# Gated slot attention: slot states made apart, the key state unturned, and the slot logits made turned for two chunks at once

**Profiler page.** How to read it: one execution, slowest core, us unless ns; L and a number is a source line. 1 busy time by engine, 2 the same in 40 slices (tenths; PEclk the granted TensorE clock), 3 DMA queues, 4 the chain that set the end, 5 groups by cost and what they waited for, 6 DMA issues and landing times.

```text
span 1359.8 us, 24123 instructions
## 1 busy us (share of the span) xinstructions
PE 1337.5 (98%) x9476; PEld 1152.1 (85%) x9476; DVE 1049.4 (77%) x1854; ACT 387.6 (29%) x791; POOL 473.4 (35%) x405
## 2 busy tenths in 40 slices
PE   7999999999999999999999999999999999999998
PEld 6788888888888888888888888888888888888776
DVE  6977777788887777778887777778788777778787
ACT  4322222224222221223331222124232122212356
POOL 3322332325332233235433223324523332324355
PEclk9999999999999999999999999999999999999999
DMA  6222313334432332343333323333433232333443
GB/s 225 78 78 79 109 55 94 115 119 148 124 88 66 104 94 79 86 155 114 128 109 94 81 83 94 97 117 106 148 113 90 79 94 70 109 86 101 125 136 120
DMA packets 117758, 142.34 MB, mean 105 GB/s; under 512 B 13072, under 2 KB 70032, under 8 KB 115472
## 3 DMA queue, kind: packets, MB, share of 16 engines
q1 hardware_dynamic: 115056, 136.11, 33.5%
q10 hardware_dynamic: 2592, 4.72, 0.9%
HBM read 90.70 MB, written 50.07 MB: 104 GB/s over the span
## 4 chain that ended last, share of the span: by engine, by line
PE 91%; DVE 4%; issue 1%; DMA 1%; SPq 1%; POOL 1%; ACT 0%; POOLq 0%; DVEq 0%; ACTq 0%
PE bank_kg L1076 14%; PE bank_t L1076 13%; PE bank_qv L1076 13%; PE bank_kg L1094 5%; PE bank_a L1128 5%; PE bank_qv L1094 4%; PE bank_kg L1097 4%; PE bank_qv L1097 4%; PE bank_qv L1096 4%; PE bank_kg L1096 4%; PE bank_wo L1372 4%; PE bank_c L1336 3%; PE bank_wo L1349 3%; PE bank_wo L1250 3%; PE bank_wo L1353 2%
## 5 line engine op out<-in xcount | busy, mean ns | idle before, releaser
L569 POOL TENSOR_TENSOR rms<-var,minus_half 128x4 f32<-128x4 f32 x64 | 65.9, 1030 | 490.6 <-DVE var L1051 490.6
L735 ACT ACTIVATE prob<-prob 128x256 f32<-128x256 f32 x64 | 26.7, 418 | 619.3 <-DVE prob L1011 619.3
L1076 PE MATMUL bank_t<-wo_hi,oT 128*128 128x512 f32 x496 | 170.4, 404 | 0.0
L1094 PE MATMUL bank_kg<-hs_hi,w_hi 128*128 128x256 f32 x496 | 145.5, 293 | 0.0
L1094 PE MATMUL bank_qv<-hs_hi,w_hi 128*128 128x256 f32 x496 | 140.2, 283 | 0.0
L513 POOL TENSOR_TENSOR qT<-rope_a,rope_b 128x512 f32<-128x512 f32 x64 | 83.8, 1309 | 161.1 <-DVE rope_b L820 161.1
L1097 PE MATMUL bank_kg<-hs_hi,w_lo 128*128 128x256 f32 x496 | 138.7, 280 | 0.0
L1096 PE MATMUL bank_qv<-hs_lo,w_hi 128*128 128x256 f32 x496 | 138.6, 279 | 0.0
L1097 PE MATMUL bank_qv<-hs_hi,w_lo 128*128 128x256 f32 x496 | 138.6, 279 | 0.0
L1096 PE MATMUL bank_kg<-hs_lo,w_hi 128*128 128x256 f32 x496 | 138.5, 279 | 0.0
L519 POOL TENSOR_TENSOR kT<-rope_a,rope_b 128x512 f32<-128x512 f32 x64 | 83.2, 1299 | 129.0 <-DVE rope_b L820 129.0
(11 more groups left out here) (232 smaller groups left out, 3352.2 us busy)
## 6 DMA issues: line engine op xcount, KB each, us to landing
w_raw<-w_groups SPq DMA_DIRECT2D x16, 1024.0 KB, 7.2
x_scratch<-part SPq DMA_DIRECT2D x64, 256.0 KB, 2.0
hs_raw<-hs_cols SPq DMA_DIRECT2D x63, 256.0 KB, 3.6
o_scratch<-o_turning SPq DMA_DIRECT2D x252, 64.0 KB, 1.8
o_turning<-o_scratch SPq DMA_DIRECT2D x63, 256.0 KB, 3.0
k_scratch<-k_blocks SPq DMA_DIRECT2D x192, 64.0 KB, 1.8
kv<-k_scratch SPq DMA_DIRECT2D x48, 256.0 KB, 2.8
part<-x_scratch SPq DMA_DIRECT2D x48, 256.0 KB, 3.3
```

The costliest lines, as they stand in the source:

```text
L569: pool.tensor_tensor(rms[:, :], var[:, :], minus_half[:, :], ALU.pow).then_inc(rms_made, 1)
L1076: mm = pe.matmul(dst, x, y, start=start and n == 0, stop=stop and n == 2, **kw)
L1094: pe.matmul(out_cols, w_hi[m][:, w_cols], hi, start=k == 0 and x == 0, stop=False, skip_group_check=True)
```

**Starting point.**

| | before |
|---|---|
| time, median of 3 runs (lowest to highest) | 1362.6 us (1359.6 to 1363.8) |
| the profiled execution: time, span | 1361.65 us, 1359.8 us |
| TensorE matmul busy | 1337.5 us (98%) |
| VectorE busy | 1049.4 us (77%) |
| ScalarE busy | 387.6 us (29%) |
| GpSimd busy | 473.4 us (35%) |
| share of TensorE in the chain that ended last | 91% |
| granted TensorE clock | 0.999 |

**Computes.**

```python
s = clip(hs @ Ws1.T @ Ws2.T + bs2, -32, 32)          # per head: T x 64
z = cumlogsumexp(s, axis=time); es = exp(s); enz = exp(-z)
A  = tril(q @ k.T) * DK**-0.5                        # q, k with rotary embedding
ok = enz * (A @ es);  qv = softmax(ok)
W2 = tril((qv * enz) @ es.T)
o  = W2 @ v
o_g = rmsnorm(o) * g_norm_weight * silu(g);  attn = o_g @ Wo.T
x = layernorm(x + attn);  out = layernorm(x + x @ (w * scale).T + bias)
```

**Patch.** The turned slot logits are made directly: a product with `ws2_part` as the fixed operand and two chunks of `u_all` as 256 moving columns gives s^T for two chunks, in every second step; VectorE clips it and ScalarE takes the exponential, where before e^s was turned by TensorE and copied. S1 and S2 are made apart: S2 with v moving (128 columns), now in the first half of the step; S1 with k as the fixed operand and e^s moving (64 columns), so that it comes out as it is used and is not turned. For that ScalarE copies k from where the DMA lands it (`k_landing`) into whole rows per head (`k_rows`). The states' PSUM halves, the copies of ScalarE and the semaphores follow. Some of GpSimd's weight work now waits for the cumulative sum of the step, and the row of the feed-forward scale is loaded into `hs_raw[0]`.

```diff
-        esT = [sb(f"esT{s}", H) for s in range(2)]
+        esT = [sb(f"esT{s}", 2 * H) for s in range(2)]
         enzT = sb("enzT", H)
...
-
-
-        esT_acc = bank_e[:, 0:H]
+        s1_acc, s2_acc = bank_c[:, 0:H], bank_c[:, H:2 * H]
+
+
...
-        def both_of(slot, h):
-            return kv[slot].rearrange("p (e a h x) -> p h e a x", e=2, a=4, x=32)[:, h, :, :, :]
+        k_landing, k_rows = kv[0][:, 0:F], kv[1][:, 0:F]
         def v_of(slot, h):
-            return both_of(slot, h)[:, 1, :, :]
+            return kv[slot].rearrange("p (e a h x) -> p h e a x", e=2, a=4, x=32)[:, h, 1, :, :]
...
+        def esT_of(n, r):
+            buffer, e = pair_of(n)
+            at = 2 * P * r + P * e
+            return esT[buffer][:, at:at + P]
...
             def load_k(n, slot):
                 sp.wait_ge(k_blocks_out, 64 * n)
-                sp.dma_start(kv[slot][:, 0:F], k_dram).then_inc(k_in, 16)
+                if n > 1:
+                    sp.wait_ge(k_rows_made, n - 1)
+                sp.dma_start(k_landing, k_dram).then_inc(k_in, 16)
...
-            def low_part(m, n, made):
+            def low_part(m, n, made, sums):
+                pool.wait_ge(cumsT_made, 2 * sums)
                 pool.wait_ge(w_hi_made, n)
                 for k in range(KT):
...
+            def exp_sT(pair):
+                turned = esT[pair % 2][:, :]
+                act.wait_ge(sT_clipped, pair + 1)
+                act.activation(turned, turned, ACT.Exp).then_inc(esT_made, 1)
...
                     round_oT()
+                if has_state(c):
+                    act.wait_ge(k_in, 16 * carried(u, c))
+                    copy(k_rows.rearrange("p (h a x) -> p h a x", a=4, x=32),
+                         k_landing.rearrange("p (a h x) -> p h a x", a=4, x=32)).then_inc(k_rows_made, 1)
                 if last and c == 2:
                     w_split(WV, next_raw_in(WV, g))
                 if left == 1:
@@ -757,20 +772,19 @@
                     rows(FIRST, 1, 1, x_row[1], x1[1])
                 if c % 2 and i + 4 <= STEPS:
                     hs_split(i + 4)
+                if left and c % 2:
+                    exp_sT((n - 1) // 2)
                 if left:
                     act.wait_ge(g_mm, n)
                     act.activation(gate[(c + 1) % 2][:, :], bank_kg[:, :], ACT.Tanh, scale=0.5).then_inc(th_made, 1)
-                    from_bank(esT[(c + 1) % 2][:, :], esT_acc, esT_mm, n, esT_made)
                 if c < 3:
                     round_oT()
                 if last and c == 2:
                     w_split(WG, next_raw_in(WG, g))
                 if has_state(c):
-                    act.wait_ge(states_mm, carried(u, c))
-                    copy(state_of(states, 0), state_of(bank_c, 0)).then_inc(k_states_made, 1)
+                    from_bank(s1[:, :], s1_acc, states_mm, carried(u, c), s1_made)
                     act.wait_ge(w2_mm, i)
-                    copy(state_of(states, 1), state_of(bank_c, 1)).then_inc(states_made, 1)
-                    from_bank(s1[:, :], s1_acc, s1_mm, carried(u, c), s1_made)
+                    copy(states[:, 0:H], s2_acc).then_inc(states_made, 1)
...
+            def clip_turned(pair):
+                dve.wait_ge(sT_mm, pair + 1)
+                dve.tensor_scalar(esT[pair % 2][:, :], bank_e[:, :], CLAMP, -CLAMP, ALU.min, ALU.max
+                                  ).then_inc(sT_clipped, 1)
...
             def sum_es(slot, n, first):
-                dve.wait_ge(esT_made, n)
+                dve.wait_ge(esT_made, (n - 1) // 2 + 1)
                 if first and n == 1:
                     dve.wait_ge(ones_set, 1)
                 for r in range(2):
                     initial = 0.0 if first else cumsT[1 - slot][:, P * r + P - 1:P * r + P]
                     cols = slice(P * r, P * r + P)
-                    dve.tensor_tensor_scan(cumsT[slot][:, cols], ones[:, :], esT_acc[:, cols], initial, ALU.mult, ALU.add
+                    dve.tensor_tensor_scan(cumsT[slot][:, cols], ones[:, :], esT_of(n, r), initial, ALU.mult, ALU.add
                                            ).then_inc(cumsT_made, 1)
...
                                          ).then_inc(eps_scaled, 1)
+                if left and c % 2:
+                    clip_turned((n - 1) // 2)
...
-            def turn_es(slot, n):
-                pe.wait_ge(es_made, n)
-                if n > 1:
-                    pe.wait_ge(cumsT_made, 2 * (n - 1))
+            def turned_logits(n, g):
+
+                pair, _ = half_of(n)
+                if pair:
+                    pe.wait_ge(sT_clipped, pair)
+                at = P * ((n - 1) % CHUNKS)
                 for r in range(2):
-                    mm = pe.transpose(esT_acc[:, P * r:P * r + P], es[slot][:, P * r:P * r + P], ident)
-                mm.then_inc(esT_mm, 1)
+                    mm = pe.matmul(bank_e[:, 2 * P * r:2 * P * r + 2 * P], ws2_part[:, g * H + P * r:g * H + P * r + P],
+                                   u_all[:, at:at + 2 * P], start=True, stop=True)
+                mm.then_inc(sT_mm, 1)
             def s2_of(h):
-                at = 2 * P * (h // 2) + P
+                at = P * (h // 2)
                 return states[64 * (h % 2):64 * (h % 2) + 64, at:at + P]
+
+            def s2_acc_of(h):
+                at = P * (h // 2)
+                return s2_acc[64 * (h % 2):64 * (h % 2) + 64, at:at + P]
...
                         mm = pe.matmul(okT_of(h), s1[:, M * h:M * h + M], head_of(qT, i, h), start=False, stop=True,
                                        skip_group_check=True)
                 mm.then_inc(okT_mm, 1)
+                if has_state(c):
+                    if i == 1:
+                        pe.wait_ge(v_made, 2)
+                    for h in range(HG):
+                        pe.matmul(s2_acc_of(h).rearrange("m (a x) -> m a x", x=32), es[now][:, M * h:M * h + M],
+                                  v_of(now, h), start=c == 0 and h < 2, stop=True, skip_group_check=True)
                 if not left:
-                    pe.wait_ge(esT_made, i)
+                    pe.wait_ge(esT_made, STEPS // 2)
...
                     u_cols = slice(P * (i % CHUNKS), P * (i % CHUNKS) + P)
-                    pe.matmul(slots_acc, u_all[:, u_cols], ws2_cols(g, last and c == CB - 1), start=True,
+                    of_group = g + 1 if last and c == CB - 1 else g
+                    pe.matmul(slots_acc, u_all[:, u_cols], ws2_part[:, of_group * H:of_group * H + H], start=True,
                               stop=True).then_inc(s_mm, 1)
+                    if c % 2:
+                        turned_logits(n, of_group)
                     if i + 2 <= STEPS:
                         pe.wait_ge(q_turned, i + 2)
@@ -1324,29 +1362,22 @@
                 for r in range(2):
                     mm = pe.transpose(bank_t[:, P * r:P * r + P], prob[:, P * r:P * r + P], ident)
                 mm.then_inc(pT_mm, 1)
-                if left:
-                    pe.wait_ge(esT_made, i)
-                    turn_es(nxt, n)
                 if has_state(c):
-                    pe.wait_ge(k_in, 16 * carried(u, c))
-                    if i == 1:
-                        pe.wait_ge(v_made, 2)
+                    pe.wait_ge(k_rows_made, carried(u, c))
                     for h in range(HG):
-                        acc = bank_c[64 * (h % 2):64 * (h % 2) + 64, 2 * P * (h // 2):2 * P * (h // 2) + 2 * P]
-                        mm = pe.matmul(acc.rearrange("m (e a x) -> m e a x", e=2, x=32),
-                                       es[now][:, M * h:M * h + M], both_of(now, h),
-                                       start=c == 0 and h < 2, stop=True, skip_group_check=True)
+                        mm = pe.matmul(s1_acc[:, M * h:M * h + M], k_rows[:, P * h:P * h + P],
+                                       es[now][:, M * h:M * h + M], start=False, stop=True, skip_group_check=True)
                     mm.then_inc(states_mm, 1)
                 elif left:
                     scores(n)
                 pe.wait_ge(pT_made, i)
-                pe.wait_ge(esT_made, i)
+                pe.wait_ge(esT_made, (i - 1) // 2 + 1)
                 if left:
                     pe.wait_ge(s_clipped, n)
                 for h in range(HG):
                     rows, at = slice(64 * (h % 2), 64 * (h % 2) + 64), slice(P * (h // 2), P * (h // 2) + P)
-                    mm = pe.matmul(w2_of(h), esT[now][rows, at], pT[rows, at], start=True, stop=True)
+                    mm = pe.matmul(w2_of(h), esT_of(i, h // 2)[rows, :], pT[rows, at], start=True, stop=True)
                 if c:
                     for h in range(HG):
                         rows, at = slice(64 * (h % 2), 64 * (h % 2) + 64), slice(P * (h // 2), P * (h // 2) + P)
@@ -1355,12 +1386,6 @@
                 mm.then_inc(w2_mm, 1)
                 if has_state(c):
                     scores(n)
-                    pe.wait_ge(k_states_made, carried(u, c))
-                    pe.wait_ge(esT_made, n)
```

(42 more changed lines are left out.)

**Effect.** Change in run time: +0.55%.

The changed kernel takes 1368.46 us (median of 5 runs, 1368.41 to 1371.52) against 1361.14 us before, a ratio of 1.0055 with a 95% interval of 1.0044 to 1.0066. It is slower by 7.3 us; the span of the profiled executions grew by 6.9 us, from 1359.8 to 1366.7 us.

The account below looks back on a forecast made before the run. The prediction took TensorE, busy for 98% of the span, to bound the kernel. From 1362.6 us it took 18 us off for TensorE's shorter work and added 4 us of waits, for 1348.5 us, range 1337 to 1361.

Parts of the forecast that it names:

- TensorE's own order of work: TensorE's sequence of products: 15 us less over 48 state steps, 3 us from other turns of e^s, together 18 us off.
- 4 us of that back as waits: New waits between TensorE and VectorE in steps with a state, counted at 4 to 5 us in all.
- S1 at 0.65 us per step: S1's 8 records on TensorE, priced between a quarter of the joint states' columns and the scores' 1.11 us.
- the rival: Slower side: loads of k hold S1 at 1.11 us, plus 0.2 us of waits per step; 1375 us; chance of slower 0.14.
- forecast at 0.51 us: S2 on TensorE, with half the moving columns, priced at half of the joint states' 1.02 us.
- The 1.60 us to be removed per step with a state: TensorE time removed: turning e^s 0.31 us, the joint states 1.02 us, turning S1 back 0.27 us.
- The turned logits at 0.13 us per step: Two TensorE products of 256 columns in every second step, 0.13 us each, so 0.13 us per step.
- 0.1 us of new waits per step with a state: Waits around W2's mask and the product with v, with VectorE's gate and sums ahead; 4 to 5 us in all.
- W2 does not wait for pT: pT ready at 649.58 us, W2 starting at about 649.7 us, so the turned prob just fits.
- VectorE's clip falls into idle time: VectorE's 512-column clip in every second step falls where VectorE is idle; it stood idle 2.05 us before pT.
- the other side's 7 + 9.6 us: Slower side: TensorE's own sum 7 us longer in state steps, plus 0.2 us of new waits per step, for 1375 us.
- the 3 us of the other turns: The other 15 turns of e^s, removed from TensorE, give about 0.18 us each, 3 us.

**Why the prediction was wrong.**

The prediction had TensorE's own order of work 18 us shorter, gave 4 us of that back as waits and so forecast 1348.5 us. The kernel takes 1368.46 us, slower than before (1361.14 us). Two things made this outcome: the gain in TensorE's order did not come, since S1 (the state k^T e^s) costs more than it was priced at and the work that it replaces costs less; and a new wait on GpSimd, which had no price, cost about 4.3 us. Of the steps of the kernel, 50 are plain ones, outside the start, the end and the changes from one group of heads to the next. They became 1.25 us shorter, where 50/64 of the forecast 14 us would be 11 us (an estimate).

- **The step that failed: S1 at 0.65 us per step, mis-sized.** It takes 0.93 us, 48 x 0.28 = 13.4 us more in all. The prediction named the mechanism, loading the full 128x128 of k, but gave it to the rival and took a value between. With half the moving columns S1 still took 0.91 us, and its weight loads spanned 0.97 us either way, so the moving columns do not set its time and the loads fit it. S2 (the state (e^s)^T v), forecast at 0.51 us, takes 0.54 us.
- **The 1.60 us to be removed per step with a state: a little too large.** It was read from one step. In a batch of four steps the turns of e^s, the joint states and the turns of S1 took 4.84 us, where the prediction's prices make 3 x 1.60 + 0.31 = 5.11 us. With S1 (2.79 us per batch, forecast 1.95) that turns the forecast gain of 1.1 us per batch into nothing; the batch in fact became 0.09 us shorter (79.24 to 79.15 us).
- **The main cause of the measured loss**, a wait that the prediction did not price at all: GpSimd now waits for the cumulative sums in front of its split of the feed-forward weights. With that one wait taken out the kernel took 1364.12 us in place of 1368.46 us, and the ratio to before fell from 1.0055 (1.0044 to 1.0066) to 1.0013 (1.0003 to 1.0022). The wait moves the end of GpSimd's work to 1275.5 us, the four row loads of 256 KB then go into the DMA queue right ahead of the store of k, k lands late, ScalarE waits 4.45 us at its copy and TensorE 2.75 us, and TensorE's granted clock is 0.57 over the next 8 us. The stretch in which this happens, from the 63rd to the 64th turn of ok (there is one turn of ok per step), is 4.26 us longer than before; without the wait it was as long as before (17.16 against 17.17 us).
- **The turned logits at 0.13 us per step: right in size (0.115 us), for a reason that was not given.** The price took two products for two records at 0.13 us each. An fp32 product such as those of the states stands in the trace as two records, and by that the price would have doubled; the turned logits' operands are held as fp32r, and the trace shows one record for each of their products.
- **0.1 us of new waits per step with a state: right in size, not in place.** The scores and the product with v, with the waits in front of them, took 0.25 us more per batch with three such steps, but nearly all of it in the first of them. W2 does not wait for pT, as said.
- **VectorE's clip falls into idle time: right.** It takes 0.68 us in 32 steps, and plain steps did not grow by it.
- **What the sums read was not looked at.** The turned e^s now lies in SBUF, and scans with both inputs there were stretched by GpSimd's subtraction from 0.85 to 2.65 us. With all four of GpSimd's new waits taken out the changes of group cost 12.6 us and the kernel takes 1372.19 us; with them they cost 1.7 us. Some of the 12.6 us is a lower granted clock there (0.91 and 0.83 over two stretches of 20 us); in the kernel with half of S1, also without the waits, they cost 8.9 us. So the waits in front of k's and v's low parts, which fall at the changes of group, save more than they cost, and the one in front of the split costs more than it saves. The fourth, in front of the scaling of the feed-forward weights, was never taken out by itself.
- **Each half alone** is near neutral: the turned logits without the new states took 1361.19 us, ratio 0.9988 (0.9978 to 0.9997), the new states without the turned logits 1362.28 us, ratio 1.0001 (0.9991 to 1.0011), both without GpSimd's waits. Together and without the waits they take 1372.19 us, so the halves do not add up. With both, TensorE waits for the mask twice at the first change of group, 1.32 and 2.13 us; with the turned logits alone 1.20 us for the mask, and 0.70 us for ScalarE. No run isolates why.
- **The sums as written** are off by little: 1362.6 - 18 + 4 makes 1348.6, and the other side's 7 + 9.6 us less the 3 us of the other turns makes about 1376 us, not 1375.
- **Left open:** 1.3 us of the lag lies before the 2nd step's turn of ok. The granted clock from 40 to 50 us is 0.87 in the changed kernel and 1.00 before, after an idle time of 1.90 us that before has as well (1.89 us). With the split's wait taken out the clock there was 0.89 and the lag 1.4 us; with all of GpSimd's new waits taken out, none of which stands that early, it was 1.00 and the lag 0.2 us. So most of the 1.3 us goes with the clock; what makes it fall in one and not in the other no run isolates.

**What to carry to other kernels.**

Price a TensorE product by the spacing of its records with the same fixed operand: where few columns move, the load of a large fixed operand can set the time (0.93 us with 64 moving columns, 0.91 us with 32), and swapping the operands to save a transpose can give all of it back. When a change moves a tensor from PSUM to SBUF, look at what VectorE reads it with and what GpSimd does at that time. And treat every new wait in a diff as work, above all in the steps at the end that are shorter than the rest: follow it to the DMA queue and to the engines that work in order behind it.

**What the runs showed of the hardware.**

- An fp32 product with a 128x128 fixed operand paced at 116 ns per record with 64 moving columns and 114 ns with 32 (0.91 / 8); with 128 moving columns the same kind of product (the scores) ran at 0.98 / 8 = 123 ns. With a fixed operand of 64 columns and 128 moving ones (S2) the pace was 0.54 / 8 = 68 ns.
- Two products with fp32r operands, 256 moving columns each, stood in the trace as two records and took 0.23 us; an fp32 product stood as two records.
- Two scans over 128 columns took 0.85 us alone, and beside GpSimd's subtraction too as long as one input came from PSUM; with both inputs in SBUF they took 2.65 us, and 1.67 us in another step, where the subtraction ended during the first scan.
- After 2.75 us without work TensorE's granted clock was 0.57 over the 8 us that followed, and S1 took 1.75 us there in place of 1.00 us. An idle time alone does not tell: in the kernel with half of S1 TensorE stood idle for 2.94 us before 979.4 us, and the granted clock from 975 to 995 us was 1.00.
- The store of k, 256 KB in four parts, took 3.22 us from the last issue to its landing with 1 MB of row loads issued 2.3 us ahead of it, and 1.75 us with them 6.6 us ahead.
